# The head of an eight-core attention and FP4-FFN kernel, rebuilt around the first score tile

**Profile.** The page is one execution under the profiler, slowest core; times in us unless marked ns, Lnnn a source line. Parts: engine busy times, 40 slices in busy tenths (PEclk is TensorE's granted clock), DMA queues, the critical chain, the costliest instruction groups (busy, mean ns, idle before and its releaser), DMA issues.

```text
span 293.6 us, 5157 instructions; the slowest of 8 cores (289.5 to 293.6 us)
## 1 busy us (share of the span) xinstructions
PE 272.7 (93%) x1873; PEld 254.1 (87%) x1873; DVE 222.7 (76%) x497; ACT 161.0 (55%) x344; POOL 145.7 (50%) x154
## 2 busy tenths in 40 slices
PE   6599999999889999999999999999999989999963
PEld 4487778898878999899999989989999989999952
DVE  0248889997967867879696785875659799899893
ACT  2244484654355857394774847729354555555443
POOL 3026995327204373847469272580464644454512
PEclk9899999999999999999999999999999999999998
DMA  4880010101000000000000000000000000000101
GB/s 106 258 255 0 0 39 1 36 2 36 2 0 1 3 9 0 2 10 0 7 6 2 27 2 0 27 2 28 3 0 27 20 18 20 18 18 24 35 18 56
DMA packets 9196, 8.21 MB, mean 28 GB/s; under 512 B 1553, under 2 KB 8914, under 8 KB 9170
## 3 DMA queue, kind: packets, MB, share of 16 engines
q1 hardware_dynamic: 8352, 7.87, 8.7%
q10 hardware_dynamic: 818, 0.00, 0.1%
HBM read 5.31 MB, written 2.10 MB: 25 GB/s over the span
## 4 chain that ended last, share of the span: by engine, by line
PE 56%; DVE 26%; ACT 6%; issue 4%; DMA 3%; POOL 3%; SPq 0%; DVEq 0%; ACTq 0%; POOLq 0%
PE psS L1231 10%; PE psS L1235 9%; PE psS L1232 9%; PE psO L1231 6%; PE psO L1235 6%; PE psO L1232 6%; DMA y_in<-in_L_attn_y_all 3%; DVE chunk_max L1104 2%; DVE pT_lo L994 2%; PE psA L1375 2%; PE psA L1424 2%; ACT probs L840 2%; DVE hamax L1015 2%; DVE ffn L1059 2%; PE psS L1247 1%
## 5 line engine op out<-in xcount | busy, mean ns | idle before, releaser
L1231 PE MATMUL psO<-v_hi,pT_hi 128*128 128x256 f32 x136 | 39.6, 291 | 0.9 <-DVE pT_lo L994 0.7
L1235 PE MATMUL psO<-v_hi,pT_lo 128*128 128x256 f32 x136 | 38.5, 283 | 0.0
L1232 PE MATMUL psO<-v_lo,pT_hi 128*128 128x256 f32 x136 | 38.5, 283 | 0.0
L439 POOL TENSOR_TENSOR xq<-xq,xscale 128x256 f32<-128x256 f32 x16 | 10.2, 638 | 50.8 <-DVE xq L433 50.8
L840 ACT ACTIVATE probs<-psS,exp_bias 128x128 f32<-128x128 f32 (+15 forms) x16 | 18.7, 1168 | 27.9 <-DVE exp_bias L1116 27.9
L1231 PE MATMUL psS<-wgu_hi,xT_hi 128*128 128x352 f32 x96 | 32.1, 334 | 0.2 <-DVE xT_lo L1005 0.2
L1231 PE MATMUL psS<-yT_hi,qT_hi 128*128 128x512 f32 (+3 forms) x80 | 30.7, 383 | 1.5 <-DVE v_lo L999 0.8
L502 POOL TENSOR_TENSOR hq<-ffn,hscale 128x704 f32<-128x704 f32 x15 | 20.8, 1390 | 20.9 <-DVE ffn L484 20.0
L1232 PE MATMUL psS<-wgu_lo,xT_hi 128*128 128x352 f32 x96 | 31.0, 323 | 0.0
L1235 PE MATMUL psS<-wgu_hi,xT_lo 128*128 128x352 f32 x96 | 31.0, 323 | 0.0
L1235 PE MATMUL psS<-yT_hi,qT_lo 128*128 128x512 f32 (+3 forms) x80 | 28.9, 361 | 0.0
(11 more groups left out here) (219 smaller groups left out, 869.8 us busy)
## 6 DMA issues: line engine op xcount, KB each, us to landing
y_in<-in_L_attn_y_all SPq DMA_DIRECT2D x8, 256.0 KB, 7.6
out<-x SPq DMA_DIRECT2D x16, 128.0 KB, 1.7
hq<-in_L_ffn_w_down SPq DMA_DIRECT2D x1, 704.0 KB, 9.0
ffn<-in_L_ffn_w_gate SPq DMA_DIRECT2D x1, 640.0 KB, 8.7
ffn<-in_L_ffn_w_up SPq DMA_DIRECT2D x1, 640.0 KB, 9.0
hT_x<-hT SPq DMA_DIRECT2D x12, 32.0 KB, 1.8
probs<-in_L_attn_Wq SPq DMA_DIRECT2D x1, 256.0 KB, 3.1
probs<-in_L_attn_Wk SPq DMA_DIRECT2D x1, 256.0 KB, 5.1
```

The source lines that it names most:

```text
L439: eng.tensor_tensor(blocks(xq[:, m % X_SLOTS, :]), blocks(xq[:, m % X_SLOTS, :]), spread(xscale[:, m % 2, :], H // BLOCK), ALU.mult).then_ ...
L1231: pe.matmul(dst, a_hi, b_hi, start=first, stop=False)
L1232: pe.matmul(dst, a_hi, b_lo, start=False, stop=False)
L1235: return pe.matmul(dst, a_lo, b_hi, start=False, stop=last)
```

**Old kernel.**

| what | before |
|---|---|
| time, median of 3 runs (lowest to highest) | 293.48 us (292.93 to 296.24) |
| the profiled execution: its time, span of its slowest core | 295.44 us, 293.6 us |
| spans of the eight cores | 289.5 to 293.6 us |
| granted TensorE clock over the span | 0.991 to 1.000 |
| PE, DVE, ACT, POOL busy over the span | 93%, 76%, 55%, 50% |
| chain that ended last | PE 56%, DVE 26%, ACT 6%, issue 4%, DMA 3%, POOL 3% |
| PE busy in 5-10, 10-15, 15-20, 20-25, 25-30 us | 3.41, 2.93, 4.81, 5.00, 4.32 us |
| granted clock in the same stretches | 1.00, 0.72, 0.94, 1.00, 1.00 |
| POOL busy in 20-25, 25-30, 30-35, 35-40 us | 2.59, 4.62, 4.92, 5.00 us |

**Reference program.**

```python
x = L0_attn_y_all                                   # (8, 2048, 256), one row of the batch on each core
q = (x @ Wq + bq) / 16;  k = x @ Wk + bk;  v = x @ Wv + bv
w = softmax(causal(q @ k.T))                        # 2048 x 2048 a core
x = layernorm(x + (w @ v) @ Wo + bo)
def fp4_linear(x, w):                               # both operands block-quantized, 16 to a block
    return fq(x) @ fq(w).T
h = silu(fp4_linear(x, w_gate)) * fp4_linear(x, w_up)   # inner width 704
x = layernorm(x + fp4_linear(h, w_down))
```

**Modification.** The whole work of tile 0 and slot 0 moves into the head. TensorE makes the Wq-Wk product in two banks ahead of y pair 0, then projects q in four half pieces, two from each y pair; a two-column product gives the shift of tile 0, so that its scores and exponentials stand ahead of the Wv-Wo product and of all values. The maxima of FIRST are split in two by the loads and stand behind the exponent's bias of tile 0. ACT's `size_of_w(FIRST)`, DVE's `w_magics(FIRST)` and `w_maxima(SECOND)` move into slot 1. GpSimd's row becomes: divide FIRST, residual 0, add FIRST, bounds SECOND, residual 1, round FIRST, scale FIRST, divide SECOND. Slots of other weight steps move by one. The load of Wv and Wo and the load of the gate get semaphores of their own. In the diff, lines taken out that the code above shows are left out in part.

```diff
@@ -71,8 +71,9 @@
 UNIT_SLOT_END = max(UNITS_LAST) + 1
-SECOND_INVERSE_SLOT, SECOND_DIVIDE_SLOT, SECOND_SIZE_SLOT, SECOND_ADD_SLOT, SECOND_ROUND_SLOT = 0, 1, 3, 3, 4
-DOWN_MAX_SLOT, DOWN_DIVIDE_SLOT, DOWN_SIZE_SLOT, DOWN_ADD_SLOT, DOWN_ROUND_SLOT = 1, 3, 5, 5, 6
+FIRST_SIZE_SLOT, SECOND_MAX_SLOT = 1, 1
+SECOND_INVERSE_SLOT, SECOND_SIZE_SLOT, SECOND_ADD_SLOT, SECOND_ROUND_SLOT = 2, 3, 3, 4
+DOWN_MAX_SLOT, DOWN_DIVIDE_SLOT, DOWN_SIZE_SLOT, DOWN_ADD_SLOT, DOWN_ROUND_SLOT = 2, 3, 5, 5, 6
...
@@ -411,6 +420,12 @@
         def piece_dst(piece, q):
             c, m = piece
             return q[:, c % 2, m, :]
+
+        def half_dst(pair, m, q):
+            return q[:, 0, m, pair_cols(pair)]
+
+        def half_bank(pair, m):
+            return (psB if m == 0 else psC if pair == 0 else psA)[:, 0:2 * P]
         def x_at(tile, stage):
...
@@ -628,13 +643,15 @@
             def weights(s):
-                if s == -1:
+                if s == 0:
                     w_divided(pool, FIRST)
+                    residual(0)
+                    w_added_magic(pool, FIRST)
                     w_bounds(pool, SECOND)
-                    w_added_magic(pool, FIRST)
-                    residual(0)
+                    residual(1)
                     w_rounded_magic(pool, FIRST)
                     w_scaled(pool, FIRST)
+                    w_divided(pool, SECOND)
                 if s == DOWN_MAX_SLOT:
                     w_bounds(pool, DOWN)
                 if s == DOWN_DIVIDE_SLOT:
@@ -671,9 +688,7 @@
                     x_bounded(m)
                 for m in x_at_slot(s):
                     xv_divided(pool, m)
-                if s == SECOND_DIVIDE_SLOT:
-                    w_divided(pool, SECOND)
-                if s % 2 == 1 and s // 2 + 1 < PAIRS:
+                if s % 2 == 1 and 1 < s // 2 + 1 < PAIRS:
                     residual(s // 2 + 1)
                 if s == EARLY + 1:
                     first_roots()
...
@@ -726,24 +740,49 @@
             act.dma_start(raw_bo, bo.rearrange("(a n) -> a n", a=1)).then_inc(bias_loaded, 16)
             act.wait_ge(turned_w, T_Q)
             act.activation(raw_qT, psS[:, 0:KH * H], ACT.Copy, scale=QSCALE).then_inc(attn_w_act, 1)
-            copy_work(*first_work[0])
-            copy_work(*first_work[1], psA)
             act.wait_ge(bias_loaded, 16 * 4)
             act.activation(raw_bq, raw_bq, ACT.Copy, scale=QSCALE).then_inc(attn_w_act, 1)
             act.wait_ge(stored[0], 16)
             spread_bias(raw_bkb, raw_bk)
-            act.wait_ge(made, M_QK)
-            act.activation(wqk_hi[:, :, :].rearrange("p k n -> p (k n)"), psS[:, 0:KH * H],
-                           ACT.Copy).then_inc(attn_w_act, 1)
+            spread_bias(raw_bvb, raw_bv)
+            for m in range(KH):
+                act.wait_ge(made, M_QK - 1 + m)
+                act.activation(wqk_hi[:, m, :], score_bank(m)[:, 0:H], ACT.Copy).then_inc(attn_w_act, 1)
+            copy_work("pair", 0)
+
+            def copy_half(pair, m):
+                act.wait_ge(proj_done, half_count(pair, m))
+                act.activation(half_dst(pair, m, qT_hi), half_bank(pair, m), ACT.Identity,
+                               bias=qbias[:, m:m + 1]).then_inc(proj_hi_set, 1)
+
+            def exponent(t):
+                act.wait_ge(max_done, after(t))
+                wait(act, turned_p, after_group(t - 1, 0) if t else 0)
+                act.activation(probs[:, t % 2, 0:(t + 1) * P], psS[:, moved(t):moved(t) + (t + 1) * P], ACT.Exp,
+                               bias=exp_bias[:, t % 2:t % 2 + 1],
+                               accum_out=row_sum[:, t % 2:t % 2 + 1]).then_inc(exp_done, 1)
+
+            def copy_v(t):
+                act.activation(v_hi[:, t, :], value_bank[:, 0:H], ACT.Copy).then_inc(v_hi_set, 1)
+
+            act.wait_ge(attn_w, A_QBIAS)
+            copy_half(0, 0)
+            copy_half(0, 1)
+            copy_work("pair", 1, psA)
             act.wait_ge(turned_w, T_V)
             act.activation(raw_vT, psS[:, 2 * ROWS:2 * ROWS + KH * H], ACT.Copy).then_inc(attn_w_act, 1)
-            spread_bias(raw_bvb, raw_bv)
-            act.wait_ge(attn_w, A_QBIAS)
-            copy_work(*first_work[2])
-            copy_work(*first_work[3], psB)
+            act.wait_ge(first_shift, 1)
+            act.wait_ge(attn_w, A_SHIFT)
+            act.activation(row_shift[:, 0:1], shift_column, ACT.Identity, bias=shift_b[:, :]).then_inc(row_shift_set, 1)
+            exponent(0)
             act.wait_ge(made, M_VO)
             act.activation(wvo_hi[:, :, 0:H], blocks(psS[:, ROWS:ROWS + KH * H], H), ACT.Copy).then_inc(attn_w_act, 1)
-            size_of_w(FIRST)
+            copy_half(1, 0)
+            copy_half(1, 1)
+            act.wait_ge(v_done, after(0))
+            copy_v(0)
+            for item in chunk_work(0):
+                copy_work(*item)
             def copy_p(tile, g):
                 if tile is not None and g < groups(tile):
@@ -817,10 +856,12 @@
                     act.wait_ge(v_done, after(t))
                     act.activation(row_shift[:, t % 2:t % 2 + 1], value_bank[:, H:H + 1], ACT.Identity,
                                    bias=shift_b[:, :]).then_inc(row_shift_set, 1)
-                    act.activation(v_hi[:, t, :], value_bank[:, 0:H], ACT.Copy).then_inc(v_hi_set, 1)
+                    copy_v(t)
                 if m3 is not None:
                     copy_x(m3)
                 copy_p(prev, 0)
+                if s == FIRST_SIZE_SLOT:
+                    size_of_w(FIRST)
                 copy_p(prev, 1)
                 if m4 is not None:
                     size_of_h(m4)
@@ -835,12 +876,7 @@
                 if s == DOWN_SIZE_SLOT:
                     size_of_w(DOWN)
                 if t is not None:
-                    act.wait_ge(max_done, after(t))
-                    wait(act, turned_p, after_group(t - 1, 0) if t else 0)
-                    act.activation(probs[:, t % 2, 0:(t + 1) * P], psS[:, moved(t):moved(t) + (t + 1) * P], ACT.Exp,
-                                   bias=exp_bias[:, t % 2:t % 2 + 1],
-                                   accum_out=row_sum[:, t % 2:t % 2 + 1]).then_inc(exp_done, 1)
-                if t is not None:
+                    exponent(t)
                     for item in chunk_work(t):
                         copy_work(*item)
                 for n in UNITS_BESIDE.get(s, ()):
...
@@ -902,9 +938,21 @@
         @block.vector
         def _(dve):
+            def gate_part_maxima():
+                gate_part = INNER // P * H
+                dve.wait_ge(gate_loaded, 16)
+                dve.tensor_reduce(winv[:, FIRST, 0:gate_part // BLOCK], blocks(w_raw[FIRST][:, 0:gate_part]), AX.X, ALU.max,
+                                  apply_absolute_value=True).then_inc(gate_maxima, 1)
+
+            def seam_maxima():
+                seam = INNER // P * H
+                dve.wait_ge(w_loaded[FIRST], 16 * 2)
+                dve.tensor_reduce(winv[:, FIRST, seam // BLOCK:DW // BLOCK], blocks(w_raw[FIRST][:, seam:DW]), AX.X, ALU.max,
+                                  apply_absolute_value=True).then_inc(w_quant[FIRST], 1)
+
             def w_maxima(n):
-                dve.wait_ge(w_loaded[n], 16 * (3 if n == FIRST else 1))
+                dve.wait_ge(w_loaded[n], 16)
                 dve.tensor_reduce(winv[:, n, :], blocks(w_raw[n]), AX.X, ALU.max,
                                   apply_absolute_value=True).then_inc(w_quant[n], 1)
@@ -942,37 +990,12 @@
             dve.wait_ge(turned_w, T_K)
...
-            dve.wait_ge(made, M_VBIAS)
-            dve.tensor_copy(vbias[:, :], psO[:, 0:H]).then_inc(attn_w, 1)
-            w_magics(dve, FIRST)
-
             def weights(s):
+                if s == FIRST_SIZE_SLOT:
+                    w_magics(dve, FIRST)
+                if s == SECOND_MAX_SLOT:
+                    w_maxima(SECOND)
                 if s == SECOND_INVERSE_SLOT:
                     w_inverse(SECOND)
                 if s == SECOND_ADD_SLOT:
@@ -1218,7 +1241,50 @@
                 if m3 == LAST:
                     hv_divided(dve, LAST)
-            for s in range(SLOTS):
+            def rest_of_half(pair, m):
+                dve.wait_ge(proj_hi_set, half_count(pair, m))
+                dve.scalar_tensor_tensor(out=half_dst(pair, m, qT_lo), in0=half_bank(pair, m),
+                                         scalar=qbias[:, m:m + 1],
+                                         in1=half_dst(pair, m, qT_hi).bitcast(F32), op0=ALU.add,
+                                         op1=ALU.subtract).then_inc(proj_lo_set, 1)
+
+            for m in range(KH):
+                dve.wait_ge(attn_w_act, B_QK_HI + 1 + m)
+                dve.tensor_tensor(wqk_lo[:, m, :], score_bank(m)[:, 0:H], wqk_hi[:, m, :].bitcast(F32),
+                                  ALU.subtract).then_inc(attn_w, 1)
+            rest_of_work("pair", 0)
+            dve.wait_ge(made, M_QBIAS)
```

(133 more changed lines are left out.)

**After the run.** Slower: a run takes 2.7% more time than it did.

| | before | after |
|---|---|---|
| median (lowest to highest), 4 runs each | 293.72 us (292.93 to 296.24) | 302.72 us (301.02 to 303.89) |
| ratio, 95% interval | | 1.0271 (1.0233 to 1.0310) |
| profiled execution: spans of the eight cores | 289.5 to 293.6 us, mean 291.1 | 295.5 to 299.2 us, mean 297.5 |
| granted clock of the cores over the span | 0.991 to 1.000 | 0.974 to 0.988 |

The change costs 2.7% by the ratio, some 8 us, and 9.0 us by the medians. The chain of waits of the slowest core after the change, core 7 (start us, us, what), shows where; it answers the earlier trace rows.

The account below looks back on a forecast made before the run. The prediction took GpSimd's weight row, through the divide of SECOND, to bound slot 3, not TensorE: the divide 1.9 us later, less some slack, a net 1.5 us, 293.5 + 1.5 = 295.0 us, range 291.3 to 297.5 us.

Parts of the forecast that it names:

- That the row and not TensorE opens slot 3: Slot 3: ACT's magnitudes of SECOND wait on the chain for GpSimd's divide, so TensorE's 4.4 us gain becomes a wait.
- That the row's start hangs on ScalarE's magnitudes and VectorE's magics of FIRST: Slot 1: GpSimd's row waits for these, estimated done at 23.4 + 3.7 = 27.1 us.
- The row's length: GpSimd's weight row: 12.85 us before, plus about 1.8 us for the bounds of SECOND inside it, 14.7 us.
- That slot 1 opens 4.4 us earlier, at 23.4 us: End of head: product ahead of pair 0, small products and two half pieces in pair 1's wait; 27.85 becomes about 23.4 us.
- That the divide of SECOND ends at 41.8 us, 1.9 us late: GpSimd ahead of slot 3: the divide ends at 41.8 us, 1.9 us later than before, delaying slot 3's exponentials equally.
- The later slots keep the delay, less some slack: Slots after slot 3: they keep the 1.9 us delay less some slack, a net 1.5 us.
- The rival of the prediction: Slot 3: TensorE has work enough behind SECOND's magnitudes, half of 4.4 us stays, 291.2 us; no separate chance given.

**Why the prediction was wrong in its size.**

The prediction said 295.0 us, 1.5 us slower, with a range of 291.3 to 297.5 us; measured were 302.72 us, 9 us slower. The main cause of the measured outcome is the new weight row, the series of steps on GpSimd that quantizes the weights, which now starts later and is longer: put into the old head alone it took 300.42 us, and with the old row put back into the new head the kernel took 297.27 us, where before and after the change stand at 293.5 and 302.7 us.

- **That the row and not TensorE opens slot 3: right.** After the change ScalarE waited 4.7 us in slot 3 for GpSimd's divide of SECOND, and the exponentials of tile 3 start 3.9 us behind the start of that divide in the kernels before and after and in four of the six runs.
- **That the row's start hangs on ScalarE's magnitudes and VectorE's magics of FIRST (the operand of GpSimd's add) in slot 1: right.** The estimate had them 3.7 us behind the opening of the slot; measured were 30.28 - 26.39 = 3.9 us. In the old head with the new row the divide of FIRST was early (17.8 us in the mean of the cores, 21.5 us with the change) and the add hardly earlier (28.28 us against 28.58 us).
- **The row's length: right.** Estimated 14.7 us; from 30.35 to 44.53 us it took 14.2 us, 1.3 us more than the 12.85 us before, by the bounds of SECOND inside it.
- **That slot 1 opens 4.4 us earlier, at 23.4 us: this is the step that failed.** It opened at 26.39 us on the slowest core. The mean of the eight cores was 25.27 us before and 24.61 us after: 0.7 us gained, not 4.4 us. Two things were wrong in the sum. The larger, 2.6 us of what is missing, is where it started: at the one core of the page, whose head was the latest of the eight (27.85 us; the others 23.64 to 26.13 us), because its second y pair came at 12.03 us and its clock was low from 10 to 15 us (0.72). The rest, 1.2 us, is that slot 1 opened at 24.61 us in the mean and not at 23.4 us. The Wq-Wk product did start earlier, on core 0 at 7.83 us in place of 10.44 us; but from its start to slot 1 that core needed 14.9 us in place of 13.6 us, since the turns of both y pairs (0.9 us) and the two-column product of tile 0's shift (0.7 us) now stand behind the product. By the trace TensorE works there without a pause from 4.5 us up to the values of tile 0, so there was no wait left to hide them in. Nor had the sum a term for a lowered clock in the new head, where core 7 had 0.50 from 15 to 20 us and took 2.97 us on the chain for the Wv-Wo product that took 1.78 us there on core 0.
- **That the divide of SECOND ends at 41.8 us, 1.9 us late: mis-sized by the step above.** It ended at 44.5 us on the slowest core and at 42.75 us in the mean. That the mean is near 41.8 us is no merit of the sum: before the change the mean was 37.3 us, not the 39.9 us of the page, so the slip is 5.4 us and not 1.9 us. The start slipped by the same 40.15 - 34.73 = 5.4 us, 4.1 us of it at the add of FIRST and 1.3 us inside the row. With the magnitudes and magics of FIRST alone put back in the head the add came 1.95 us earlier and the time was 299.62 us.
- **"The later slots keep the delay, less some slack", 1.5 us net: wrong.** There is no slack. From tile 4's exponentials on, every core of every profiled kernel needs 245.2 to 245.7 us. Instead of giving back, slot 3 adds 0.95 us: VectorE's add of SECOND took 2.57 us where it had taken 1.62 us, since GpSimd's residual now runs beside it (45.78 to 47.04 us on core 7); with the old order of the row it took 1.62 us again.
- **The rival of the prediction, that ScalarE's magnitudes of SECOND do not hold slot 3 (291.2 us): refuted** by the same 4.7 us. Putting them, and VectorE's add, behind the exponentials of slot 3 freed tile 3 by 5.6 us and tile 4 by 2.0 us only (300.50 us), because the late row then holds the first weight unit and slot 4.

The account in the mean of the profiled cores is 4.1 + 1.3 + 0.95 = 6.4 us against 6.34 us at tile 4. The time is that of the slowest core. The mean span over all executions with listed cores rose by 298.1 - 290.4 = 7.7 us, and the slowest core stood 2.7 us above the mean in place of 1.7 us. The wider spread came with the new head in most runs but not in all: it was 2.2 us in the new head with the old row, 1.7 us there with the earliest row, and 1.4 us in the old head with the new row. Part of it is the clock in the head: in the run with fillers in slots 3 and 4, core 7 had 0.50 and 0.53 from 15 to 25 us and took 301.6 us, while core 6, with 1.00 there, took 296.1 us.

Two things stay open. The new head with the old row costs 3.8 us by the medians (297.27 against 293.49 us), 2.9 us by the ratio (1.0099, interval 1.0061 to 1.0138). In its profiled execution the divide of FIRST starts at 21.0 us in place of 18.2 us, since the maxima stand behind tile 0's exponent bias in VectorE's queue. The run that moved them ahead of it, and the magnitudes and magics of FIRST forward too, took 297.15 us, 3.1 us over the kernel before beside it: slot 1 opened 1.1 us later than in the kernel before, behind a TensorE wait of 2.6 us on the slowest core, and tile 1's exponentials came 1.7 us later, with TensorE at a granted clock of 0.50 (27 to 32 us on that core). That shows two ways to lose what the head gains; it doesn't show that no order keeps it. And why the granted clock falls on some cores in the new head was not isolated: TensorE had worked without a pause since 4.5 us when it fell at about 14 us on core 7, and core 0 kept 1.00 with the same instructions.

The Trainium skill, in "TensorE: Matmul & The Clock Gate", section "Terms", prices a throttled stretch at its length times the missing share of the clock. By that rule core 7's stretch from 48 to 55 us, granted 0.50 for most of it, would cost about 3.4 us, an estimate. The run with the fillers disagrees for this place: the clock stayed at 1.00 and the time at 303.01 us. TensorE's work wasn't on the chain here.

**What to carry to other kernels.**

A side row of work on a slow engine (here GpSimd's 14 us) has a deadline like the main path: before moving one of its inputs into a later slot, find who waits for its end and by how much. Before the change the divide ended 0.07 us before ScalarE took its result, so a delay at the row's start had nothing to hide in: 1.95 us less of it gave 1.93 us at tile 4's exponentials. And sum a head over all cores, by the first instruction behind it, before pricing what leaves it: the page shows the slowest core, which had waited 2.1 us for its second y pair, the others 0 to 1.4 us.

**What was not expected of the hardware.**

- **Where a two-input VectorE instruction met one of GpSimd, the one that started second nearly stood still.** VectorE's `scalar_tensor_tensor` on 128 x 1408 (both tensors in SBUF) and its neighbour on GpSimd, before the change and after it (start us, us, instruction, idle before):

```profile
41.37 1.62 DVE L918 SCALAR_TENSOR_TENSOR ffn<-nx,ffn 128x1408 f32<-128x1408 f32 x1 [0.16 <-ACT nx L716]
41.83 1.53 POOL L514 TENSOR_SCALAR winv<-winv 128x88 f32<-128x88 f32 x1
```

```profile
45.78 1.26 POOL L641 TENSOR_TENSOR y_in<-y_in,vbias 128x512 f32<-128x512 f32 x1
45.96 2.57 DVE L966 SCALAR_TENSOR_TENSOR ffn<-nx,ffn 128x1408 f32<-128x1408 f32 x1 [4.99 <-ACT nx L730]
```

After the change GpSimd's residual was first, and VectorE lost 0.95 us of the 1.08 us that they overlapped. Before it VectorE was first, and GpSimd's second step of the bounds took 1.53 us, where it took 0.51 us after the change. In the run with the earliest row the overlap was 0.3 to 0.45 us, and the VectorE instruction took 1.78 to 1.93 us. The Trainium skill, "GPSIMD Engine Reference", section "8. Key points", says that GpSimd shares its SBUF interfaces with VectorE and contends with VectorE instructions of two SBUF inputs. The trace agrees: this one has two, `nx` and `ffn`.
- **A throttled TensorE behind a long wait cost nothing where its work was off the chain, and about 1 us where it was on it.** Filling the waits of slots 3 and 4 brought the granted clock from 0.50 and 0.81 to 1.00 and the time not at all (303.01 against 302.72 us). In the run with the earliest row the clock fell to 0.50 ahead of slot 1, whose products the exponentials of tile 1 wait for, and from the opening of the slot to these it took 4.0 us, against 2.9 us with the old row in the new head at a full clock.
